# Marking gathered rows four blocks behind the freed slot instead of eight, in a relational graph layer on one core

## The chip, the cores and the metric

One Trainium2 chip, one core of it. The metric is device time in microseconds from the start to the end of one execution; lower is better. The kernel before takes 3481.71 us (median of 3 runs, 3479.43 to 3484.23).

## What is computed

6250 nodes with 256 features, 100,000 edges sorted by destination, 8 edge types, float32 throughout. Two relational graph layers come first, then a mixture of 8 experts with the best 2 for each node. The graph layer is this:

```python
def _rgcn_conv(x, W, Wroot, b, src, dst, etype):
    N, R = x.shape[0], W.shape[0]
    xs = x[src]
    seg = dst * R + etype
    sums = segment_sum(xs, seg, num_segments=N * R)
    cnt = segment_sum(ones_like(xs[:, 0]), seg, num_segments=N * R)
    mean = (sums / maximum(cnt, 1.0)[:, None]).reshape(N, R, -1)
    return x @ Wroot + b + einsum('nrd,rde->ne', mean, W)

h = relu(_rgcn_conv(layernorm(x), W1, Wroot1, b1, ...))
x = x + _rgcn_conv(h, W2, Wroot2, b2, ...)
x = x + ffn(layernorm(x))
```

The destination of an edge is drawn as 6250 times the square of a uniform number, cut to a whole number. Nodes with a small number therefore have many edges, and nodes with a large number have few.

## The kernel before

**Blocks and windows.** The edges are cut into 784 blocks of 128. A gather (line 507, on POOL, an indirect DMA) brings the source rows of one block into a slot of a ring of 16 slots in SBUF. A row holds 256 high and 256 low halves in f16. Destinations are cut into 49 tiles of 128 nodes, and each tile into 8 windows of 16 nodes; a window has 16 x 8 = 128 (node, edge type) sums. Two windows make a couple; a tile has four couples. The tiles are worked in nine runs that alternate between tiles with many edges and tiles with few (RUNS), and a run that starts inside a block gathers that block again, so that there are 792 gathers in a layer and 1584 in all.

**A step** adds one block to one window: PE multiplies the ring's rows (lines 1376 and 1377) by a selector, a 128x128 matrix of zeros and ones that says which row belongs to which sum. Every window has at least two steps. The selectors of its first two blocks are made by DVE at line 1028, two couples ahead. A window that touches more blocks has a loop for each further one: DVE makes the selector at line 1036, and PE waits for it and does the step (`more_sums`). Between the steps PE does products with the layer's weights (line 1400) and transposes of the means (line 1392), and DVE makes the low halves of the means (line 1071). A couple's work on DVE begins when PE reports that couple's sums done; DVE then makes the selectors of the next couple's further blocks, and after that the low means of this one.

**Who lets whom go.** Four engines stand in a ring. POOL issues gather b >= 16 when `slots_free` has reached b - 15. SyncE raises `slots_free` (line 399, in `freed`) when PE's count of steps has reached the last step on the slot's old block. SyncE also raises `rows_ready` (line 395, in `landed`), by one for each block in order, when that block's gather has landed. PE waits for `rows_ready` at the first step of a window, up to the window's second block. DVE waits for it before each selector of line 1036. SyncE does both in one list, in program order: at n it first waits until the slot of block n is free, and then until block n + AHEAD has landed. Blocks 0 to AHEAD - 1 are marked before the loop. The loop runs over turns of 16 slots, and at the head of a turn SyncE loads 16 registers with the step counts (line 403).

While this goes on, ACT scales the sums by the counts and casts them, ACT's queue stores the rows of the first layer for the second, and in the second layer it loads the expert weights to find their largest value. The second layer's gathers begin when all rows of the first are stored.

Of the kernel before, what the change touches and what calls it, by code (L numbers as in the profile page):

```python
def build_program(nc, x, src, dst, edge_type, gnn_w, gnn_root, gnn_bias,
# [32 lines left out]
    assert FULL == NAT - 1 and 1 < REST <= ROW  # L34
    EVEN = FULL // 16 * 16
    RING = 16
    AHEAD = RING // 2
    RUNS = ((0, 1), (13, 28), (1, 3), (28, 36), (3, 6), (36, 43), (6, 9), (43, 49), (9, 13))
    COUNT = len(RUNS)
    ORDER = [t for a, b in RUNS for t in range(a, b)]  # L40
# [59 lines left out]
    with ctx:  # L100
# [255 lines left out]
        def _(sp):  # L356
# [33 lines left out]
            for layer in range(2):  # L390
                regs = [sp.alloc_register(f"sp_free{layer}_{s}") for s in range(RING)]

                def landed(turn, s):
                    sp.wait_ge(gathered[s], turn * 16 + 16 * (USES[s] * layer + 1))
                    sp.sem_inc(rows_ready[layer], 1)

                def freed(s):
                    sp.wait_ge(steps_done[layer], sp.snap(regs[s], donate=True) & MASK)
                    sp.sem_inc(slots_free[layer], 1)  # L399
                for s in range(AHEAD):  # L400
                    landed(0, s)
                with sp.Fori(0, TURNS) as u:
                    sp.load(regs, free_meta[0:1, ds(u * RING, RING)])
                    for s in range(RING):
                        freed(s)
                        landed(u if s < AHEAD else u + 1, (s + AHEAD) % RING)
                sp.load(regs, free_meta[0:1, TURNS * RING:(TURNS + 1) * RING])
                for n in range(TURNS * RING, GATHERS - AHEAD):
                    if n < TURNS * RING + OVER:
                        freed(n % RING)  # L410
                    landed((n + AHEAD) // RING, (n + AHEAD) % RING)
                sp.sem_inc(rows_ready[layer], 1)
                for r in regs:
                    sp.free_register(r)
# [1149 lines left out]
```

## Time and profile before

| | |
|---|---|
| median of 3 runs | 3481.71 us (3479.43 to 3484.23) |
| the profiled execution | 3478.36 us |
| its span, from the first to the last instruction | 3476.6 us |
| mean granted TensorE clock in it | 0.838 of full speed |
| PE busy | 2472.2 us (71%) |
| POOL busy | 1870.3 us (54%) |
| DVE busy | 1788.6 us (51%) |
| ACT busy | 1215.6 us (35%) |
| gathers of line 507 | 1584, 966 ns each in the mean, the first at 84 us, the last at 2639 us |

The graph layers fill most of the span, up to some 2650 us. Busy time tells little where engines hand work to each other through waits; a wait is read from the idle time in front of an instruction and from what ended it. "issue" means that the trace shows no semaphore that ended the idle time, "SPq L395" and "SPq L399" are SyncE's instructions that raise `rows_ready` and `slots_free`. SyncE itself is all sequencer, so its own waits are a view of their own.

### The profile page before, as it was taken

The page shows a single profiled execution, that of the slowest core. Times are in us where ns is not written, and L with a number is a line of the kernel's source. Part 1 is how long each engine was busy: PE and PEld are TensorE (multiplying, and loading weights), DVE is VectorE, ACT ScalarE, POOL GpSimd, SP SyncE. Part 2 cuts the span into 40 slices and gives each one's busy share as a digit, 9 for nine tenths or more (in the row PEclk, how much of TensorE's full clock was granted, in tenths as well). Part 3 has the DMA queues.
Part 4 walks back from the last instruction along what each step waited for, and adds up shares of the span by engine and source line. Part 5 has one row for each costly group of instructions (what it writes and reads, how often), then busy time and mean ns, then how long its engine had stood idle before and what let it go on. Part 6 is the DMA issues. An engine that isn't in the chain of part 4 may idle for free.

```text
span 3476.6 us, 82156 instructions
## 1 busy us (share of the span) xinstructions
PE 2472.2 (71%) x19212; PEld 1831.6 (53%) x19213; DVE 1788.6 (51%) x4994; ACT 1215.6 (35%) x2325; POOL 1870.3 (54%) x1980
## 2 busy tenths in 40 slices
PE   1245777578677786346787687687787438999999
PEld 0013555256465564114565365475666327888887
DVE  7424555345355554123554344354555437787777
ACT  5102344134243343012343133143443125555554
POOL 1566656656655654666666656655563643343333
PEclk9557999689798899558998688798998559999999
DMA  6223322223222232323333333333335343222221
GB/s 217 73 85 111 89 88 89 88 87 91 87 88 86 88 88 67 88 80 99 98 100 101 94 97 103 94 101 99 98 103 164 107 133 122 94 74 69 71 70 60
DMA packets 165490, 333.25 MB, mean 96 GB/s; under 512 B 36078, under 2 KB 102346, under 8 KB 165288
## 3 DMA queue, kind: packets, MB, share of 16 engines
q0 software_dynamic: 91632, 247.48, 23.6%
q10 hardware_dynamic: 33872, 43.92, 3.9%
q1 hardware_dynamic: 39912, 41.03, 3.8%
q8 instruction: 26, 0.43, 0.0%
q14 instruction: 48, 0.39, 0.0%
HBM read 285.39 MB, written 49.07 MB: 96 GB/s over the span
## 4 chain that ended last, share of the span: by engine, by line
PE 44%; issue 25%; DVE 9%; DVEq 8%; another core or an unknown queue 7%; SPq 2%; ACT 1%; DMA 1%; POOLq 0%; ACTq 0%; POOL 0%
PE more_banks L1400 13%; PE sum_banks L1376 9%; PE sum_banks L1377 7%; PE more_banks L1527 4%; PE more_banks L1392 3%; PE sum_banks L1527 3%; PE sum_banks L1537 3%; DVEq L1036 2%; DVEq L1033 2%; DVE sels L1036 2%; DVEq L1019 1%; DVE stage L1071 1%; DVE sels L1028 1%; PE sum_banks L1418 1%
## 5 line engine op out<-in xcount | busy, mean ns | idle before, releaser
L507 POOL DMA_INDIRECT ring<-table,tabs x1584 | 1530.7, 966 | 1044.0 <-SPq L399 659.4
L1376 PE MATMUL sum_banks<-ring,sels 128*128 x2348 | 727.9, 311 | 654.0 <-issue 419.8
L1400 PE MATMUL more_banks<-weights,stage 128*128 128x256 f16 x5292 | 919.8, 290 | 17.5 <-issue 16.8
L1377 PE MATMUL sum_banks<-ring,sels 128*128 x2348 | 734.0, 314 | 41.8 <-issue 39.3
L1376 PEld LDWEIGHTS sum_banks<-ring,sels 128*128 128x128 f16 (+1 forms) x2348 | 242.4, 103 | 954.4 <-issue 923.3
L671 ACT ACTIVATE stage<-sum_banks,inv 128x256 f16<-128x256 f32 x784 | 328.1, 473 | 784.5 <-issue 299.3
L1400 PEld LDWEIGHTS more_banks<-weights,stage 128*128 128x128 f16 x5292 | 531.6, 104 | 131.0 <-issue 30.6
L1028 DVE SCALAR_TENSOR_TENSOR sels<-lane,win_off,tabs 128x256 f16<-128x256 f16 x792 | 349.7, 483 | 427.0 <-remote 166.9
L642 ACT ACTIVATE stage<-more_banks 128x1024 f16<-128x1024 f16 x392 | 402.1, 1026 | 439.1 <-remote 414.2
L1036 DVE TENSOR_SCALAR sels<-lane,win_off,tabs 128x128 f16 x780 | 260.7, 334 | 501.5 <-issue 339.3
L1071 DVE SCALAR_TENSOR_TENSOR stage<-sum_banks,inv,stage 128x256 f16<-128x256 f32 x784 | 347.2, 480 | 53.0 <-issue 35.9
L1377 PEld LDWEIGHTS sum_banks<-ring,sels 128*128 128x128 f16 (+1 forms) x2348 | 242.3, 103 | 116.5 <-issue 66.9
L1392 PE MATMUL more_banks<-ident,stage 128*128 128x128 f16 x3136 | 270.4, 232 | 33.3 <-issue 22.7
L550 POOL DMA_INDIRECT out<-edge_work,lot_ids x106 | 109.5, 1033 | 332.9 <-DVE edge_work L1297 316.8
L669 ACT ACTIVATE stage<-sum_banks 128x256 f16<-128x256 f32 x196 | 75.2, 384 | 543.1 <-DVE inv L1061 163.6
L1392 PEld LDWEIGHTS more_banks<-ident,stage 128*128 128x128 f16 x3136 | 225.5, 105 | 70.2 <-issue 38.0
L1058 DVE TENSOR_SCALAR inv<-sum_banks 128x2 f32 (+1 forms) x196 | 31.2, 159 | 374.1 <-PE more_banks L1400 142.3
L1537 PE MATMUL sum_banks<-weights,edge_work 128*128 128x256 f16 x1824 | 208.3, 275 | 9.5 <-DVE edge_work L1281 9.5
L748 ACT ACTIVATE stage<-sum_banks,edge_work,undo 128x256 f32<-128x256 f32 x212 | 117.2, 562 | 238.8 <-PE sum_banks L1527 214.4
L1537 PEld LDWEIGHTS sum_banks<-weights,edge_work 128*128 128x128 f16 x1824 | 179.2, 99 | 32.5 <-issue 10.5
L543 POOL DMA_INDIRECT edge_work<-out,old_ids x106 | 110.9, 1047 | 83.3 <-issue 76.0
L1279 DVE TENSOR_SCALAR edge_work<-stage,scales 128x256 f16<-128x256 f32 x212 | 76.0, 359 | 109.4 <-issue 57.7
(318 smaller groups left out, 2409.7 us busy)
## 6 DMA issues: line engine op xcount, KB each, us to landing
ring<-table,tabs POOLq DMA_INDIRECT x1584
weights<-L_ffn_W ACTq DMA_DIRECT2D x96, 178.5 KB
stage<-L_ffn_W ACTq DMA_DIRECT2D x16, 1024.0 KB
edge_work<-lot_in SPq DMA_DIRECT2D x54, 260.0 KB
table<-edge_work ACTq DMA_DIRECT2D x49, 128.0 KB
lot_in<-sels SPq DMA_DIRECT2D x8, 260.0 KB
weights<-L_gnn_W SPq DMA_DIRECT2D x2, 1024.0 KB, 8.3
weights<-L_gnn_W ACTq DMA_DIRECT2D x2, 1024.0 KB
```

The lines of the kernel that those rows point to most:

```text
L507: pool.indirect_dma_start(ring_rows[:, b % RING, 0:2 * D], None, tables[layer], bass.IndirectOffsetOnAxis(row_tab[:, b:b + 1], 0)).then_in ...
L642: act.activation(means[:, par, :, :, 2 * k * WIN:(2 * k + 2) * WIN].rearrange("p q r (v n) -> p v (q r) n", v=2), ps_turn[slot].rearrange( ...
L671: act.activation(mean16[:, slot, h, 0:D], ps_sum[slot][h][:, 0:D], ACT.Copy, scale=inv[:, ds(c * 2 + h, 1)]).then_inc(mean_high[layer], 1)
L1028: return v.scalar_tensor_tensor(sel[:, slot, h], lane16[:].unsqueeze(1).to_broadcast([P, 2, P]), win_off[:, ds(w, 1)], key_tab[:, ds((need ...
L1036: v.tensor_scalar(flat(sel_more[:, ds(block & (RING - 1), 1), :]), lane16[:], win_off[:, ds(w, 1)], key_tab[:, ds(block, 1)], ALU.add, ALU ...
L1071: v.scalar_tensor_tensor(mean16[:, slot, h, D:2 * D], ps_sum[slot][h][:, 0:D], inv[:, ds(c * 2 + h, 1)], mean16[:, slot, h, 0:D], ALU.mult ...
L1376: pe.matmul(to[:, 0:D + 1], hot, ring_row[:, ds(at + D, D + 1)], start=first, stop=last, skip_group_check=True)
L1377: return pe.matmul(to[:, 0:D], hot, ring_row[:, ds(at, D)], start=False, stop=last, skip_group_check=True)
L1392: out = [pe.transpose(ps_turn[slot][:, (4 * h + q) * P:(4 * h + q + 1) * P], mean16[:, slot, h, q * P:(q + 1) * P], ident16[:]) for h in r ...
L1400: return [pe.matmul(ps_out[par], rows[:, xp * KD + k, :], w16[:, wp, k, r * D:(r + 1) * D], start=part == PART_ORDER[0] and n == 0, stop=p ...
L1527: ins = pe.matmul(hid_bank[c % 4], up_sb[slot][:, wp, k, c * P:(c + 1) * P], lotT[:, zp, k, :], start=k == 0 and (wp, zp) == PART_PAIRS[0] ...
L1537: ins = pe.matmul(bank[2 + h][:, 0:D], hidT[:, hp, c, h * P:(h + 1) * P], down_sb[slot][:, wp, c, :], start=c == 0 and (hp, wp) == PART_PA ...
```

## The change

AHEAD becomes 4, so that SyncE waits for "block n is done" and then for "block n + 4 has landed". The second edit keeps each wait of a slot with the right turn: slot (s + AHEAD) % 16 belongs to the same turn as long as s + AHEAD is below 16. With AHEAD of 8 both forms of that condition were the same.

```diff
     RING = 16
-    AHEAD = RING // 2
+    AHEAD = RING // 4
     RUNS = ((0, 1), (13, 28), (1, 3), (28, 36), (3, 6), (36, 43), (6, 9), (43, 49), (9, 13))
@@
                     for s in range(RING):
                         freed(s)
-                        landed(u if s < AHEAD else u + 1, (s + AHEAD) % RING)
+                        landed(u if s < RING - AHEAD else u + 1, (s + AHEAD) % RING)
                 sp.load(regs, free_meta[0:1, TURNS * RING:(TURNS + 1) * RING])
                 for n in range(TURNS * RING, GATHERS - AHEAD):
                     if n < TURNS * RING + OVER:
```

The ring keeps its 16 slots, the order of the tiles, gathers and steps stays, and the other engines' programs are the same.

## Rows read from the trace of the kernel before

**Rows 1.** Stages of 100 us: busy time (instructions) by engine, clock, DMA share, GB/s.

```profile
core 0: us, PE busy (x) PEld busy (x) DVE busy (x) ACT busy (x) POOL busy (x), PEclk, DMA share, GB/s
...
600.00:700.00 100.00, 57.43 (x288) 31.36 (x288) 30.91 (x92) 12.75 (x23) 61.83 (x66) 0.68 0.30 89
...
1000.00:1100.00 100.00, 86.77 (x795) 69.58 (x795) 62.59 (x184) 52.14 (x97) 57.78 (x61) 0.96 0.30 89
```

**Rows 2.** SyncE's own waits, whole span: line, releaser: us, times, longest.

```profile
SPq L399 <- PE sum_banks L1377: 1251.2, 701, 5.1
...
SPq L395 <- DMA ring<-table,tabs: 36.1, 6, 30.4
```

**Rows 3.** Waits of all engines, whole span: us, times, longest.

```profile
POOL ring L507 <- SPq L399: 659.4, 562, 13.9
...
DVE sels L1036 <- SPq L395: 157.7, 184, 7.4
PE sum_banks L1376 <- DVE sels L1036: 154.3, 164, 4.5
...
PE sum_banks L1376 <- SPq L395: 28.7, 35, 7.9
```

**Rows 4.** Timeline of DVE, dense windows: start, length, instruction, [idle before <-releaser].

```profile
645.01 0.32 DVE L1036 TENSOR_SCALAR sels<-lane,win_off,tabs 128x128 f16 x1 [2.55 <-issue]
649.12 0.32 DVE L1036 TENSOR_SCALAR sels<-lane,win_off,tabs 128x128 f16 x1 [3.80 <-issue]
...
656.01 0.32 DVE L1036 TENSOR_SCALAR sels<-lane,win_off,tabs 128x128 f16 x1 [0.41 <-SPq L395]
656.73 0.31 DVE L1036 TENSOR_SCALAR sels<-lane,win_off,tabs 128x128 f16 x1 [0.41 <-SPq L395]
...
661.60 0.31 DVE L1036 TENSOR_SCALAR sels<-lane,win_off,tabs 128x128 f16 x1 [2.41 <-SPq L395]
664.55 0.36 DVE L1036 TENSOR_SCALAR sels<-lane,win_off,tabs 128x128 f16 x1 [2.64 <-issue]
```

**Rows 5.** Timeline of PE in the same stretch.

```profile
648.46 0.39 PE L1376 MATMUL sum_banks<-ring,sels 128*128 x1 [3.24 <-issue]
...
656.88 0.28 PE L1376 MATMUL sum_banks<-ring,sels 128*128 x1 [0.49 <-DVE sels L1036]
...
657.84 0.28 PE L1376 MATMUL sum_banks<-ring,sels 128*128 x1 [0.52 <-issue]
```

**Rows 6.** Timeline of POOL in the same stretch.

```profile
643.99 0.94 POOL L507 DMA_INDIRECT ring<-table,tabs  x1 [0.30 <-issue]
645.24 0.95 POOL L507 DMA_INDIRECT ring<-table,tabs  x1 [0.30 <-issue]
646.52 0.95 POOL L507 DMA_INDIRECT ring<-table,tabs  x1 [0.33 <-SPq L399]
649.44 0.94 POOL L507 DMA_INDIRECT ring<-table,tabs  x1 [1.98 <-SPq L399]
```

**Rows 7.** Timeline of a couple with thin windows, PE and DVE.

```profile
1003.62 0.28 PE L1376 MATMUL sum_banks<-ring,sels 128*128 x1
...
1004.51 0.16 DVE L1058 TENSOR_SCALAR inv<-sum_banks 128x2 f32 x1 [1.94 <-issue]
...
1004.73 0.27 PE L1376 MATMUL sum_banks<-ring,sels 128*128 x1
...
1006.05 0.32 DVE L1036 TENSOR_SCALAR sels<-lane,win_off,tabs 128x128 f16 x1
```

**Rows 8.** Costliest groups: instruction, xcount, busy us, mean ns, idle before and releaser.

```profile
L1036 DVE TENSOR_SCALAR sels<-lane,win_off,tabs 128x128 f16 x780 | 260.7, 334 | 501.5 <-issue 339.3
```

**Rows 9.** SyncE's loads of 16 registers, line 403: ns least/median/most, first and last start.

```profile
L403 SPq TENSOR_LOAD <-tabs x96: 3/710/1008, 118.8 to 2601.3; - x96
```

**Rows 10.** Timeline at the head of the second layer, POOL's second gather and PE's first step.

```profile
1387.15 0.95 POOL L507 DMA_INDIRECT ring<-table,tabs  x1 [0.30 <-issue]
...
1390.03 0.39 PE L1376 MATMUL sum_banks<-ring,sels 128*128 x1 [7.90 <-SPq L395]
```

## The prediction

> **What bounds the kernel now.** I read the stage table first, then SyncE's own waits, then everybody's waits, then two stretches of the timeline, one with many edges in a window and one with few. The stage table [rows 1] shows the point that surprised me. One stretch of 100 us has PE busy 57 us and the other 87 us, yet POOL starts 66 gathers in the one and 61 in the other, about 1.5 to 1.6 us each, though a gather takes 0.95 us and the next can follow 1.25 us after it [rows 6]. Neither engine is full. The graph layers are a ring of waits: POOL waits for SyncE to give a slot back, 659.4 us in all [rows 3], and SyncE waits for PE to finish with the slot, 1251.2 us [rows 2]. SyncE hardly ever waits for a gather: 36.1 us in six waits, 30.4 us of them one wait, at the head of the second layer [rows 2]. How long a gather takes to land can be bounded there: the second gather of the layer starts at 1387.15 and the first step on its rows at 1390.03 [rows 10], so 2.9 us at most. With a ring of 16 at 1.5 us each a gather has landed long before SyncE marks it.
>
> So a mark is not late because rows are late. SyncE goes through its list in order, "block n is free, block n+8 has landed", and a landed block becomes visible only when PE has done with the block eight places before it. The DVE rows of the dense stretch show that: before the selectors of 656.01 and 656.73 DVE was held by SyncE's mark [rows 4], while PE does a step each 0.95 us [rows 5]. That is 157.7 us of DVE's idle time in the whole run, and PE's waits for a selector are 154.3 us, for a mark 28.7 us [rows 3].
>
> **A second thing in the dense stretch** matters for the cover. DVE pauses 2.55 us and 3.80 us before the selectors of 645.01 and 649.12, with no releaser, and PE pauses 3.24 us before the step of 648.46 [rows 4, 5], both in the middle of a loop. Just before, POOL had started gathers 1.25 us apart, six in a row, of which the last three stand in [rows 6], and the second pause ends about when POOL has had to wait, before 649.44.
>
> **The change, part by part.** AHEAD goes from 8 to 4. No instruction of PE, DVE, ACT or POOL is added or removed. SyncE still issues 1584 marks and 1552 slot returns; before a layer's loop it makes four marks instead of eight, and behind the loop four more. The second edit only moves the turn count to the slots where s+4 passes 16, so that each wait still stands for the same gather. No DMA of SyncE's queue lies between the moved marks, and POOL's queue is the same.
>
> *What it takes away.* The slot return of block n+1 stood behind the landing of block n+8; now it stands behind that of n+4. This can give back only what SyncE waits for gathers inside the loop, 36.1 less 30.4, at most 6 us [rows 2]; the long wait is for the first rows and stays. I take nothing.
>
> *What it adds.* Block n+4 is visible only when block n is done, so DVE and PE see four blocks instead of eight. Three places can feel it.
>
> (a) Selectors of dense windows. There are 780 selectors at line 1036 in both layers [rows 8], 390 each. Destination nodes are 6250 times the square of a uniform number, so tiles 0 to 12 (1664 nodes) hold the share sqrt(1664/6250) = 0.516 of the edges, some 403 of 784 blocks; their 104 windows touch about 403 + 104 blocks, less the two first of each, 299 selectors a layer, 598 in all. From "block n done" to the step on block n+4 PE has three steps in between, 2.9 us at 0.95 us [rows 5]. In that time SyncE marks, DVE goes round its loop (0.41 us of idle time and 0.31 us [rows 4]) and PE takes up the selector; PE's rows show about 0.5 us idle before a step that a selector released [rows 5]. That leaves 1.6 us of cover, where eight blocks left 5.4 us. A pause of DVE alone, 2.5 to 3.8 us, no longer fits under it and costs 0.9 to 2.2 us; one that PE shares costs nothing, since PE stands as long. [Rows 4] come from a stretch of 25 us with 14 selectors and two pairs of pauses (645.01 and 649.12, 661.60 and 664.55), one pair for 7 selectors. That makes 85 pairs in all, from 0 to 2.2 us each, so 0 to 187 us. The nearest rows show PE and DVE pausing together, so I sit low: 0.4 us each, **34 us**.
>
> (b) Selectors of thin windows, 780 - 598 = 182. DVE makes one 1.5 us after it has taken up the couple (1004.51 to 1006.05 [rows 7]). Those of a couple's first window see blocks that are done; those of the second, about 91, wait for a block that PE has in hand at that time. From 0 to 0.5 us each; I take 0.2 us, **18 us**.
>
> (c) PE's own wait for rows at the start of a window. It needs a block whose mark stands behind a block that the window before used. Two first steps of windows are 1.1 us apart (1003.62 and 1004.73 [rows 7]), and a mark follows its release in far less, except where SyncE reloads its 16 registers, 96 times, 710 ns in the median and 1008 ns at most [rows 9]. Bounds 0 and 96 x 1.0 us = 96 us; the wait of today is 28.7 us in 35 cases [rows 3], so I count one reload in eight at the median of 0.71 us, **8 us**.
>
> *What hides part of it.* All of (a) and some of (c) falls in dense stretches. There POOL waits while PE is late, and the pauses end about when POOL waits, so a step that comes late may shorten the next pause. Half of what falls there is given back, **20 us** (0 to 40).
>
> Sum: 34 + 18 + 8 - 20 = about +40 us. The profiled execution took 3478.4 us (span 3476.6 and 1.8 us around it), 3.4 us under the median of three, 3481.7; +40 on its time is 3518, and on the median 3522. I say **3520 us**.
>
> **A rule to weigh.** The pauses stand in the middle of DVE's loop, behind a run of gathers [rows 4, 6]. The Trainium skill (Runtime: NRT & Kernel Launch, Instruction fetch mechanics) says that a taken branch whose target is outside the pages held forces a fetch before execution goes on. By that rule pauses would belong to the branches, come as often after the change as before, and rival 2 below would have no chance; the sum would stay. The trace does not agree well: the loop's other turns, with the same branch, take 0.7 us (656.01 to 656.73 [rows 4]).
>
> **Rivals.** *1. The cover of four is enough.* PE and DVE pause together, marks arrive within the 1.6 us, and (a) to (c) are nothing: 3482 us, within 7 us. For it: gathers landed long ago, and SyncE's work for a mark is short. Against it: PE already waits 154.3 us for selectors with twice the cover [rows 3].
>
> *2. Faster.* The pauses follow gathers that start 1.25 us apart. If the shorter leash holds PE back just after a pause, slots come free more evenly, POOL starts fewer gathers in a row, and pauses become rarer. A pair costs about 5.5 us (2.55 + 3.80 less two ordinary gaps of 0.41 us [rows 4]), 85 pairs 470 us; one in nine fewer is 52 us: 3430 us. It decides if POOL's gathers four or more in a row become clearly fewer. Against it: PE's steady step of 0.95 us is under POOL's 1.25 us, so slots still come free faster than POOL can fill them.
>
> *3. Much slower.* DVE's pauses do not coincide with PE's, and each is paid: 85 x 1.25 = 106 us for (a), 30 us for (b), 25 us for (c), nothing hidden: +160 us, 3642 us. It decides where PE's idle time before line 1376 for selectors doubles.
>
> **How the numbers follow.** Forecast +8 us (term (c) alone is left) to +95 us ((a) at twice its price, nothing given back), 0.57; rival 1, 0.22; rival 2, 0.11; rival 3, 0.10. The forecast's own range is 3490 to 3577. The range that should hold 8 in 10 takes in rival 1 and the small end of rival 2, and leaves rival 3 out: 3466 to 3577. A measurement of this kernel tells about 0.2%, 7 us, from no change: slower 0.57 + 0.10 = 0.67, same 0.22, faster 0.11.
>
> **What would show it.** In the new trace DVE's idle time before line 1036 behind SyncE's mark grows well above 157.7 us, whatever the time does, because the leash is shorter. If (a) and (b) are right, PE's idle time before line 1376 for DVE's selector grows by some 40 to 60 us; if (c) is, PE's wait for SyncE's mark grows from 28.7 us to 35 to 60 us. POOL's wait for slots grows by about what the layers lose. The expert stage behind the graph layers has to keep its length. The prediction is wrong if the waits of DVE grow and PE's do not (rival 1), or if POOL's wait for slots falls and the layers shorten (rival 2).

## The result and the profile after

The changed kernel takes 3498.94 us in the median of 23 runs (3490.97 to 3507.51), the kernel before 3483.97 us in 23 runs beside them: 1.0043 times as long [1.0032, 1.0053], or 15 us more (11 to 18). A second series of 12 runs gave 1.0032 [1.0023, 1.0042], 11 us. It is slower, as forecast, but by less than half of the +38 to +40 us that was forecast.

The profiled execution of after has a span of 3507.1 us, 30.5 us above that of before; that is more than the medians differ. The graph layers, from PE's first step of a layer to its last, are 14.5 and 5.5 us longer. Another 10.9 us lie behind them in the expert stage, 823.8 us before and 834.7 after. They do not belong to the change: further profiles gave that stage 832.2 us in the kernel before and 824.3 in the changed one.

The page's groups of after, each with busy time, mean ns of one, and the idle time before it with what ended most of it (the selectors' row of before is in [rows 8]):

```profile
L507 POOL DMA_INDIRECT ring<-table,tabs x1584 | 1528.9, 965 | 1065.3 <-SPq L399 683.1
L1376 PE MATMUL sum_banks<-ring,sels 128*128 x2348 | 726.8, 311 | 672.9 <-issue 458.7
L1036 DVE TENSOR_SCALAR sels<-lane,win_off,tabs 128x128 f16 x780 | 260.4, 334 | 607.4 <-SPq L395 323.0
```

The waits of all engines of after, whole span (us, times, longest), which answer to [rows 3]:

```profile
POOL ring L507 <- SPq L399: 683.1, 572, 13.9
PE sum_banks L1376 <- issue: 458.7, 542, 8.0
...
DVE sels L1036 <- SPq L395: 323.0, 264, 5.2
DVE sels L1036 <- issue: 273.2, 322, 7.4
...
PE sum_banks L1376 <- DVE sels L1036: 129.0, 155, 3.5
...
PE sum_banks L1376 <- SPq L395: 32.4, 38, 7.9
```

SyncE's own waits of after, which answer to [rows 2]:

```profile
SPq L399 <- PE sum_banks L1377: 1285.9, 738, 5.4
...
SPq L395 <- DMA ring<-table,tabs: 34.7, 4, 31.0
```

By these rows DVE's wait for SyncE's mark doubles, 157.7 to 323.0 us, while 66 us go from its idle time without a releaser (339.3 before, 273.2 after). Before its selectors DVE is idle 106 us more in all (607.4 after, 501.5 in [rows 8]). Of these PE feels little. Its idle time behind a selector even falls, 154.3 to 129.0 us, while that behind "issue" grows from 419.8 to 458.7; the two together grow by 13.6 us. In a second pair of profiles (e9 and e10 below) the first row stays, 144.1 to 144.4 us, and the second grows from 427.7 to 452.7. SyncE waits for a gather no longer than before: 34.7 us against 36.1.

**What the rows do not say.** A row names what came last, not what was waited for. So I took from both traces, for each of the 780 selectors, the end of the SyncE instruction that marks its block, and set it beside the end of DVE's work before. A selector is held if its mark comes more than 0.1 us after that work. For selectors of [rows 4], before (us):

```
block  mark given  selector starts
342    649.26      656.01
343    649.67      656.73
347    655.77      661.60
```

The rows put all three down to SyncE's mark, and all three marks had been there for 5.8 us and more. Over both layers it looks like this (selectors held, and us):

| | dense tiles 0 to 12 (598 selectors) | thin tiles 13 to 48 (182) |
|---|---|---|
| before | 33, 32 us | 0, 0 us |
| after | 240, 290 us | 24, 38 us |

So some four fifths of the 157.7 us of before were no wait for a mark, and the added holding is 297 us, not 165. Part of it costs DVE nothing, since a turn of its loop takes about 0.4 us between two selectors in any case: counted only from 0.4 us behind the work before, the held time is 20 us before and 232 after. Of these added 213 us 106 are new idle time of DVE; the rest must stand where DVE had been idle before, in pauses, which I did not follow one by one. And 15 us is what the time shows.

**Where in the layers.** The next two fences cut the first layer into the stretches of the first four runs of tiles (tile 0; 13 to 27; 1 and 2; 28 to 35), from PE's first step of each run to that of the next. The columns are those of [rows 1]; the number behind the window is its length. Before, then after:

```profile
119.95:298.90 178.95, 76.55 (x271) 28.39 (x272) 47.63 (x131) 5.59 (x12) 112.10 (x114) 0.51 0.32 96
298.90:597.37 298.47, 230.76 (x1939) 168.98 (x1939) 163.69 (x472) 122.08 (x223) 180.79 (x187) 0.95 0.30 88
597.37:722.55 125.18, 73.15 (x374) 40.75 (x375) 39.98 (x121) 16.64 (x31) 78.33 (x83) 0.69 0.29 88
722.55:854.56 132.01, 110.97 (x1005) 87.64 (x1005) 78.36 (x230) 63.62 (x120) 77.77 (x81) 0.97 0.30 88
```

```profile
119.51:302.22 182.71, 75.97 (x272) 28.53 (x272) 46.85 (x130) 4.99 (x11) 111.35 (x114) 0.50 0.31 94
302.22:603.30 301.08, 234.17 (x1939) 171.41 (x1939) 163.87 (x473) 122.66 (x224) 181.03 (x187) 0.94 0.30 87
603.30:735.88 132.58, 73.87 (x375) 41.76 (x375) 40.65 (x121) 16.53 (x31) 80.86 (x85) 0.66 0.29 86
735.88:863.56 127.68, 109.59 (x1006) 86.35 (x1005) 78.00 (x230) 64.29 (x120) 74.90 (x78) 0.99 0.30 88
```

Tiles 1 and 2 are 7.4 us longer with the same work: PE is busy 0.7 us more, so neither the clock nor the work made them longer. The thin runs go up by 2.6 and down by 4.3. Summed over the nine runs, the dense tiles 0 to 12 and the thin tiles 13 to 48 take (us):

| | dense, layer 1 | thin, layer 1 | dense, layer 2 | thin, layer 2 |
|---|---|---|---|---|
| before | 628.8 | 622.0 | 644.4 | 618.3 |
| after | 641.6 | 623.7 | 650.9 | 617.4 |
| second profile of before | 626.3 | 629.1 | 643.8 | 617.3 |
| second profile of the change | 640.1 | 626.2 | 650.3 | 616.9 |

Both pairs say the same: the dense tiles lose 19 and 20 us over both layers, the thin ones 1 us and minus 3. Among the dense tiles the pairs differ: tiles 1 and 2 take 13.6 of the 19 us in the first pair and 6.5 of the 20 in the second.

**One couple, closely.** The entry from thin into dense tiles, at the first couple of tile 1, takes 18.5 us before (597.37 to 615.88) and 23.1 us after (603.30 to 626.42). The timeline (start, length, instruction, idle time before it) of before:

```profile
597.37 0.28 PE L1376 MATMUL sum_banks<-ring,sels 128*128 x1 [1.07 <-issue]
...
599.28 0.31 DVE L1036 TENSOR_SCALAR sels<-lane,win_off,tabs 128x128 f16 x1 [0.41 <-issue]
...
600.40 0.28 PE L1376 MATMUL sum_banks<-ring,sels 128*128 x1 [0.56 <-issue]
...
600.80 0.36 DVE L1036 TENSOR_SCALAR sels<-lane,win_off,tabs 128x128 f16 x1 [1.20 <-SPq L395]
...
601.52 0.39 PE L1376 MATMUL sum_banks<-ring,sels 128*128 x1 [0.72 <-DVE sels L1036]
```

And of after:

```profile
603.30 0.28 PE L1376 MATMUL sum_banks<-ring,sels 128*128 x1 [1.10 <-SPq L395]
...
605.50 0.28 PE L1377 MATMUL sum_banks<-ring,sels 128*128 x1
...
607.05 0.32 DVE L1036 TENSOR_SCALAR sels<-lane,win_off,tabs 128x128 f16 x1 [2.25 <-SPq L395]
607.73 0.28 PE L1376 MATMUL sum_banks<-ring,sels 128*128 x1 [1.95 <-issue]
...
613.13 0.94 POOL L507 DMA_INDIRECT ring<-table,tabs  x1 [0.30 <-issue]
614.38 0.95 POOL L507 DMA_INDIRECT ring<-table,tabs  x1 [0.30 <-issue]
615.64 0.31 DVE L1036 TENSOR_SCALAR sels<-lane,win_off,tabs 128x128 f16 x1 [2.80 <-issue]
616.99 0.37 PE L1376 MATMUL sum_banks<-ring,sels 128*128 x1 [3.92 <-issue]
```

Before, the third of the couple's further selectors starts 1.91 us after the couple's first step (599.28), and its mark had been given at 592.81. After, the same selector starts 3.75 us after the first step (607.05). Its mark stands behind the return of the slot that the first step frees, and SyncE made that return at 606.60, 2.9 us after the step's end at 603.70. PE's fifth step uses this selector; it follows at 4.43 us instead of 3.03 us. PE's wait stands there as "issue", though it ends 0.36 us after the end of the selector (607.05 + 0.32 to 607.73). Before, the step of 601.52 starts the same 0.36 us after its selector and is put down to DVE. So PE's wait for a late selector can stand in either row. Of the couple's 4.6 us these 1.4 us are the late selector; the rest are longer pauses later in the couple, whose cause this stretch alone doesn't show.

### The profile page after: what moved, and what is told of

Its sections match the earlier page's. It is cut to its first block, busy times and chain, and to the rows that moved or that the text cites. A ratio compares the mean times of both kernels' runs of the same rounds, so it can differ in the third digit from the quotient of the medians.

```text
span 3507.1 us, 82204 instructions
## 1 busy us (share of the span) xinstructions
PE 2470.9 (70%) x19212; PEld 1830.6 (52%) x19213; DVE 1787.8 (51%) x4994; ACT 1213.9 (35%) x2325; POOL 1864.7 (53%) x1980
## 4 chain that ended last, share of the span: by engine, by line
PE 46%; issue 22%; DVE 10%; another core or an unknown queue 8%; DVEq 6%; SPq 2%; ACT 2%; DMA 1%; POOLq 0%; ACTq 0%; POOL 0%
PE more_banks L1400 13%; PE sum_banks L1376 9%; PE sum_banks L1377 8%; PE more_banks L1527 4%; PE more_banks L1392 3%; PE sum_banks L1527 3%; PE sum_banks L1537 3%; DVEq L1036 2%; DVE sels L1036 1%; DVEq L1033 1%; DVEq L1019 1%; DVE stage L1071 1%; PE sum_banks L1418 1%; DVE sels L1028 1%
## 5 line engine op out<-in xcount | busy, mean ns | idle before, releaser
L1376 PE MATMUL sum_banks<-ring,sels 128*128 x2348 | 726.8, 311 | 672.9 <-issue 458.7
L1036 DVE TENSOR_SCALAR sels<-lane,win_off,tabs 128x128 f16 x780 | 260.4, 334 | 607.4 <-SPq L395 323.0
```

What stands on the lines that cost most here:

```text
L1036: v.tensor_scalar(flat(sel_more[:, ds(block & (RING - 1), 1), :]), lane16[:], win_off[:, ds(w, 1)], key_tab[:, ds(block, 1)], ALU.add, ALU ...
L1376: pe.matmul(to[:, 0:D + 1], hot, ring_row[:, ds(at + D, D + 1)], start=first, stop=last, skip_group_check=True)
```

## The experiments

Three theories. **A**: DVE makes the selectors of dense windows later because it may look only four blocks ahead. **B**: PE's own wait for the first rows of a window is what costs. **C**: SyncE's list itself, in its new order, costs. The runs stand in the order in which they were made. e5 to e8 ran on another chip, on which the kernel before takes 3441 us; each ratio is to the kernel before on the same chip.

**e1: the short leash for DVE alone, PE at eight.** SyncE counts a second semaphore, four blocks ahead at the start and one more behind each mark, and DVE waits for that.

```diff
+                sp.sem_inc(sel_rows[layer], 4)
@@ in the loop, behind landed(...)
+                        sp.sem_inc(sel_rows[layer], 1)
@@ more_blocks
-                        v.wait_ge(rows_ready[layer], i + 1)
+                        v.wait_ge(sel_rows[layer], i + 1)
```

A last increment behind the loop, not printed here, lets the last blocks through.

> SyncE marks rows for PE eight blocks behind the freed slot, as before, and raises a second count for DVE's selector loop four blocks behind. Theory A (DVE's selectors of dense windows are what comes late): the loss of the change comes back in full, 1.003 to 1.006 of the kernel before, DVE's idle time before line 1036 (1038 here) behind SyncE near the changed kernel's 323 us, and the lost time in tiles 0 to 2. Theory B (PE's own wait for the first two rows of a window is what comes late): no loss, 0.999 to 1.001. Theory C (neither wait, but SyncE's list itself): within 0.001 of the kernel before too, apart from one more semaphore instruction for each block, so A against the other two.

Measured: 1.0052 [1.0039, 1.0066]. The loss is there with PE at eight, but SyncE has an instruction more for each block, and this run alone cannot say what that costs; e5 measures it.

**e2 and e3: no mark for DVE at all.** DVE's loop waits only until the selector's slot is free, and PE waits itself for the mark of each further block; AHEAD is 4 in e2 and 8 in e3. An increment by 16 ahead of the loop is not printed.

```diff
+                    sp.sem_inc(sel_free[layer], 1)
@@ more_blocks
-                        v.wait_ge(rows_ready[layer], i + 1)
+                        v.wait_ge(sel_free[layer], i + 1)
@@ PE's loop of further blocks
+                            pe.wait_ge(rows_ready[layer], i + 1)
```

> Marks four behind, as in the changed kernel, but DVE's selector loop waits for the freed selector slot alone (16 ahead) and PE itself waits for the mark of each further block, one wait more for each of 780 steps. Theory A: DVE runs ahead, the loss goes: at most 1.001 of the kernel before plus the price of PE's wait, which the run with eight shows; equal to that run within 0.001. Theory B: PE still sees four blocks, the loss of 0.004 over the run with eight stays. Theory C: the loss stays too.

> The same with marks eight behind: the pair of the run with four. All theories: 0.995 to 1.005 of the kernel before; if DVE's leash of eight costs something too, below 1.000. Theory A: the same time as with four; B and C: 0.004 less.

Measured: 1.0242 [1.0227, 1.0257] and 1.0242 [1.0224, 1.026], 84 us more either way, and far above the 0.995 to 1.005 that I had expected. With DVE untied from the marks it no longer matters whether they stand four or eight behind, which speaks for A. But the price of untying hides anything smaller: a wait of PE in front of each of 780 steps and an instruction more of SyncE. Taking e5's 0.33% for SyncE's, some 73 us are left, 0.09 us for each of PE's steps. The two were not tried apart.

**e4: three blocks ahead**, an edit of the changed kernel.

```diff
-    AHEAD = RING // 4
+    AHEAD = 3
```

> The changed kernel with three instead of four. Theory A by my terms: cover 1.6 us less one step of 0.95 us is 0.65 us, so most pauses of DVE alone cost one step more, and PE's wait at window starts joins in: +25 to +60 us beyond the changed kernel, 1.012 to 1.022. Theory B: thin windows come late, since their first steps are 1.1 us apart: the loss lies in the thin tiles, 13 to 48, and PE's idle time behind SyncE's mark rises from 32 us to over 60 us. Theory C (SyncE's list): about as the changed kernel, 1.004.

Measured: 1.0073 [1.0059, 1.0087], below what was expected. The price rises more slowly than I had reckoned from the cover that is left, a first sign that a selector's delay and PE's are not the same. PE's own wait for marks rises to 57.5 us, close to the 60 that B named, but the thin tiles, where B would lose, take 622.4 and 618.0 us, as before.

**e5 and e6: PE's first rows.** e5 is the control: DVE waits for a second count that stands eight ahead, so nothing but SyncE's added instruction is new. In e6 the second count stands four ahead, and PE's wait at the start of a window uses it, with DVE at eight.

```diff
@@ e6, PE at the first step of a window
-                        pe.wait_ge(rows_ready[layer], need[h] & MASK)
+                        pe.wait_ge(sel_rows[layer], need[h] & MASK)
```

> The control of the run in which DVE alone has the short leash: the same second count and the same added semaphore instruction of SyncE for each block, but eight behind for DVE too. Theory A: the added instruction costs nothing, 0.999 to 1.001 of the kernel before. Theory C (SyncE's list is what costs): as slow as the run with DVE at four, 1.004 to 1.006.

> The other half: PE's wait for the first two rows of a window goes by the count four behind, DVE's selectors by the one eight behind. Theory A: within 0.001 of its control with eight and eight. Theory B: 0.003 to 0.005 above the control, lost in thin tiles too. My term (c) of the forecast was 8 us, 0.002.

Measured: 1.0033 [1.0015, 1.0051] for the control and 1.003 [1.0014, 1.0046] for e6. PE's own wait four behind shows no cost beyond the control, so nothing speaks for B; but the difference of the two medians, 1 us, is uncertain by some 8 us, so a small cost could hide there. The control missed the 0.999 to 1.001 that I expected of it: one more semaphore instruction of SyncE for each block costs about 11 us. So e1's 0.52% less 0.33% leaves 0.2% for DVE's leash, with wide bounds, and C is still open: the length of SyncE's list does cost, and only e11 tells the leash from the list.

**e7 and e8: two and twelve ahead.** The edit is that of e4 with 2 and 12.

> Two instead of four or three. From eight to four the kernel lost about 0.004, to three 0.007. With two, PE's first step of a window needs a block whose mark stands behind the last block of the window before, so PE itself has to wait for every window: if a release takes SyncE 1.4 us in the median, as the times between a step's end and the slot's return suggest, 392 windows a layer lose up to 1 us each: 1.05 to 1.25. Theory A alone (selectors of dense windows) would give 1.010 to 1.02, with thin tiles unchanged.

> Twelve instead of eight: DVE may be 12 blocks ahead, but a slot comes back only behind the landing of the block 12 places on, so that four gathers at most are under way. Theory A: DVE's leash at eight still holds DVE 157.7 us, most of it unused lead, so 0.997 to 1.001 of the kernel before. If a gather's 2.9 us to land and POOL's 1.25 us a gather make the landing late, SyncE waits for gathers far above 36 us and it is slower, 1.01 or more.

Measured: 1.0153 [1.0128, 1.0178] and 1.000 [0.9982, 1.0018]. The 1.05 to 1.25 that waits of PE in every window would have given did not come; the time lies in A's range. With the marks and selectors of each trace set side by side as above, the leashes stand like this:

| blocks ahead | selectors held, us | DVE's row for marks, us | ratio to eight |
|---|---|---|---|
| 12 | 6, 8 us | 146.0 | 1.000 |
| 8 | 33, 32 us | 157.7 | 1 |
| 4 | 264, 329 us | 323.0 | 1.0043 |
| 3 | 441, 523 us | 489.2 | 1.0073 |
| 2 | 608, 685 us | 648.8 | 1.0153 |

At twelve almost nothing is held, DVE's row hardly shrinks, and nothing is gained: eight had been cover enough. From eight to four and from four to three a microsecond of holding costs about a twentieth of a microsecond of time (15 by 297; 0.0030 x 3488 = 10 by 194), from three to two, across the two chips, a sixth (0.0080 x 3441 = 28 by 162). For two ahead (waits of all engines, whole span):

```profile
DVE sels L1036 <- SPq L395: 648.8, 476, 6.0
...
PE sum_banks L1376 <- DVE sels L1036: 229.7, 272, 4.1
```

Only there does PE's row for selectors grow, and only there do the thin tiles lose: over both layers some 15 us more than in e8's profile on the same chip, beside some 44 us in the dense ones.

**e9 and e10: the change and the kernel before once more**, unedited, for a second pair of profiles and tighter times.

> The changed kernel once more, beside a profile of the kernel before on the same chip, to place the loss. Theory A: of the 15 us some 12 to 20 lie in tiles 0 to 12, most of them in tiles 1 and 2, thin tiles within 4 us of before. Theory B: the thin tiles lose 10 us or more. Theory C: spread over all tiles by their blocks. All: 1.003 to 1.006.

> The kernel before, for its profile on this chip and as a measure of what the comparison can tell: all theories 0.998 to 1.002.

Measured: 1.0032 [1.0023, 1.0042] and 0.9995 [0.9983, 1.0007]. Their profiles are in the table by tiles above. The loss in the dense tiles and the unchanged thin ones are as A expected; that most of it would lie in tiles 1 and 2 did not come true here.

**e11: DVE's leash alone, with SyncE's list of before.** DVE waits until four marks more than it needs are there; SyncE's last increment grows by four so that the last blocks are let through. No instruction is added anywhere.

```diff
-                sp.sem_inc(rows_ready[layer], 1)
+                sp.sem_inc(rows_ready[layer], 5)
@@ more_blocks
-                        v.wait_ge(rows_ready[layer], i + 1)
+                        v.wait_ge(rows_ready[layer], i + 5)
```

> SyncE's program is that of the kernel before, with nothing added for each block; DVE's selector loop waits for a mark four blocks further on, which is the same leash as in the change, and PE's wait stays at eight. Theory A: the whole loss, 1.003 to 1.006, within 0.0015 of the changed kernel on this chip, with DVE's idle time behind SyncE's mark at 300 us or more. Theory B and C: 0.999 to 1.001.

Measured: 1.0042 [1.0026, 1.0059], where the change itself gave 1.0032 [1.0023, 1.0042] beside it. Its waits (all engines, whole span):

```profile
DVE sels L1036 <- SPq L395: 319.9, 265, 10.1
...
PE sum_banks L1376 <- DVE sels L1036: 146.2, 153, 6.2
...
PE sum_banks L1376 <- SPq L395: 26.3, 29, 7.9
```

DVE waits as long as in the changed kernel (323.0 us in 264 waits), PE's wait for marks is no longer than before (28.7), and the dense tiles are 14.1 and 6.8 us longer than in the first profile of before. A is shown: what the change costs is DVE's leash. Within these intervals, a few microseconds wide, nothing is left for C or B.

**e12: marks in pairs, eight behind.** The two blocks of a pair raise one semaphore when they land, and SyncE waits for it once and marks both. POOL's gathers and the marks ahead of the loop and behind it are changed to match, which is not printed here.

```diff
-                    sp.wait_ge(gathered[s], turn * 16 + 16 * (USES[s] * layer + 1))
-                    sp.sem_inc(rows_ready[layer], 1)
+                    sp.wait_ge(gathered[GROUPS + s // 2], turn * 32 + 32 * (USES[s] * layer + 1))
+                    sp.sem_inc(rows_ready[layer], 2)
@@
-                        landed(u if s < AHEAD else u + 1, (s + AHEAD) % RING)
+                        if s % 2:
+                            landed(u if s < AHEAD else u + 1, (s - 1 + AHEAD) % RING)
```

> Marks eight behind, two blocks at a time behind one wait, so that SyncE has half an instruction less for each block. One instruction more for each block cost 0.0033. If that price holds the other way too: 0.998 to 0.999, if the later mark of a pair's first block does not cost as much (it has seven blocks of lead instead of eight). Theory A says nothing against it: 0.998 to 1.001. If SyncE's list is not what the time hangs on: 1.000.

Measured: 0.9972 [0.9958, 0.9986], 3478.54 us against 3487.79, faster than both kernels. The profile gives the thin tiles 618.9 and 611.0 us, some 3 to 10 us less in a layer than either profile of before, and the dense tiles no gain (633.0 and 646.4). That fits e5 from the other side: an instruction less for each second block is worth about 9 us. Where they come from is argued, not shown: SyncE's list lies on the way from PE's step to POOL's next gather, but POOL's wait for slots is 681.0 us here, no less than in the two profiles of before (659.4 and 678.8), and the pairing also moves the marks.

## Why the prediction was right in direction and wrong in size

**What bounds the kernel** was half right. SyncE hardly waits for gathers (34.7 us), and slot returns that no longer stand behind a landing eight blocks on gave nothing, as I took it. But I read the 157.7 us of [rows 3] and the selectors of 656.01 and 656.73 in [rows 4] as held by a mark at eight blocks. The 0.41 us before each of these two are an ordinary turn of DVE's loop, and most of the row is such turns and pauses; about 32 us were held. From that misreading came the argument against rival 1, that PE already waits for selectors with twice the cover.

**(a), selectors of dense windows: about right net, and by luck.** The sum had 34 us of loss and 20 us given back, 14 us net. The dense tiles lose 19 and 20 us in the two pairs of profiles; loss and give-back cannot be measured apart. The leash on DVE is the cause, as forecast: e11 has nothing else and loses as much. But what uses up the cover is not what I named. I let 85 pairs of pauses of DVE break through a cover of 1.6 us, with marks that come at once. The 85 came from a stretch with many pauses: the whole trace of before has 69 idle times of 2 us and more in front of line 1036, not 170. If SyncE's marks stood 0.1 us behind the end of the step that frees the slot, 130 selectors of the changed kernel would be held, for 68 us; 264 are, for 329 us. By that reckoning four fifths of the holding come from slots that are returned late. The row that was to show it failed too: PE's wait for selectors was to grow by 40 to 60 us; it fell by 25.3 in one pair and stayed in the other, while "issue" grew by 38.9 and 25.0.

**(b), selectors of thin windows: the step that failed.** I counted 91 such selectors at 0.2 us, 18 us in all, and the thin tiles lose 1 us in one pair and gain 3 in the other. The waits of the run of tiles 13 to 27 in the first layer show why (298.90 to 597.37 before, 302.22 to 603.30 after). Before:

```profile
PE sum_banks L1376 <- issue: 25.8, 56, 1.8
PE sum_banks L1376 <- DVE sels L1036: 14.9, 12, 3.0
...
PE sum_banks L1376 <- SPq L395: 5.7, 9, 1.1
DVE sels L1036 <- SPq L395: 0.5, 1, 0.5
```

After:

```profile
PE sum_banks L1376 <- issue: 24.4, 51, 2.4
PE sum_banks L1376 <- DVE sels L1036: 19.3, 18, 2.2
DVE sels L1036 <- SPq L395: 18.8, 11, 3.1
PE sum_banks L1376 <- SPq L395: 4.7, 9, 1.1
```

The leash does hold DVE there, 11 times and for 18.8 us, but PE's three rows make 46.4 us before and 48.4 after. Over all thin tiles 24 selectors are held for 38 us, twice my 18 us, and the tiles are no longer for it. I priced the term by the delay at DVE; what counts is what of it reaches PE, and of these 38 us nothing that the profiles can tell did.

**(c), PE's own wait for marks: too large as well.** I took 8 us. PE's row grew by 3.7 us, 28.7 to 32.4, and by 5.9 in the second pair, 28.3 to 34.2, both below the 35 to 60 that I named. e6 shows no cost beyond its control, if only to within some 8 us, and e11, with PE at eight, loses as much as the change. With (b) and (c) at nothing the sum is 34 - 20 = +14 us, against the 15 and 11 that were measured; that what is left of it comes so near is the luck of (a).

**Rivals.** Rival 1 (a cover of four is enough) is out, since both intervals lie above 1, but two of the three places are covered. Rival 2 (faster) decided if POOL's gathers four or more in a row became clearly fewer. Counted from the starts of line 507 less than 1.35 us apart, there are 140 such rows of gathers before and 140 after, and 141 and 141 in the second pair. PE's idle times of 2 us and more before line 1376 number 83 before and 84 after, and 95 and 93. Rival 3 (every pause paid) is out by the same measure as (b): PE's wait for selectors did not double. POOL's wait for slots grew by 23.7 us where the layers lost 20, as forecast, and by 10.9 in the second pair where they lost 17; but the two profiles of before differ by 19.4 us in that row, so it shows little.

**The rule on fetches.** The pauses stand behind gathers 1.25 us apart, as before: DVE's of 2.80 us and PE's of 3.92 us in the couple above end at 615.64 and 616.99, behind the gathers of 613.13 and 614.38. The Trainium skill (Runtime: NRT & Kernel Launch, Instruction fetch mechanics) would put them to taken branches. As a bet on rival 2 it came out right, since pauses did not become rarer, but the trace does not agree with the cause. The loops take the same branches without a pause elsewhere (0.7 us a turn in [rows 4]). And the profile lists the DMA packets that bring instructions; the page of before has these in the whole span:

```profile
q8 instruction: 26, 0.43, 0.0%
q14 instruction: 48, 0.39, 0.0%
```

In tiles 1 and 2 of the first layer there is one, at 640.4 us, beside ten idle times of 2 us and more of DVE before line 1036 and six of PE before line 1376. So most of these pauses come with no fetch that the profile shows, and what causes them stays open.

## What to carry to other kernels

Price a shorter leash by what of the delay reaches the engine that sets the pace, stage by stage: DVE's selectors were held 297 us longer here, and the time grew by 15. Before a wait is taken as the cost of a leash, set the event waited for beside the start of the waiting instruction: a row names only what came last. And count the instructions of the engine that passes slots round a ring, since they lie on its path even where that engine mostly waits.

## What was not expected of the hardware

- **A slot can come back well after PE's step.** The prediction took a mark to follow its release in far less than 1.1 us. The mark does follow the slot's return in 0.07 us, but the return comes late. For the return of 606.60 no step of PE ends between 605.78 and 608.13, so whichever it stood for had ended 0.8 us before at the least; by the list of steps it was the one that ended at 603.70. Before, the same return lags its step by the same 2.9 us (597.76 to 600.65). From the modelled end of the step to the return it takes 1.1 to 1.7 us in the median of thin tiles, and 0.2 to 0.9 us in dense ones, but there over 3 us in one case of ten. The lags of all 1552 returns of the changed kernel add up to 2070 us, and 1186 us of them pass before SyncE has come to the return in its list; the rest it stands at the return itself. What holds it there is not settled: SyncE's own pauses, PE's count, or an end of PE's step that is later than modelled.
- **Small instructions in a ring.** One semaphore instruction more of SyncE for each block costs 0.33% (e5), one less for each second block, with the marks in pairs, brings 0.28% (e12). Waits of PE in front of 780 steps, with an instruction of SyncE for each block, cost 2.4% (e2, e3).
